# Layer 0's update written token by token from tile 7 on, its sum turned through DRAM

**Profile.** The page is one execution under the profiler, slowest core; times in us unless marked ns, Lnnn a source line. Parts: engine busy times, 40 slices in busy tenths (PEclk is TensorE's granted clock), DMA queues, the critical chain, the costliest instruction groups (busy, mean ns, idle before and its releaser), DMA issues.

```text
span 532.3 us, 9378 instructions
## 1 busy us (share of the span) xinstructions
PE 521.4 (98%) x3500; PEld 478.2 (90%) x3500; DVE 326.7 (61%) x829; ACT 210.6 (40%) x493; POOL 173.1 (33%) x162
## 2 busy tenths in 40 slices
PE   5999999999999999999999999999999999999997
PEld 5888899998999999899998989999898999989897
DVE  4888676655567665556765555685555667555321
ACT  3646433425344242525424353443435334343211
POOL 6462222434331343422234342223433223341100
PEclk9899999999999999999999999999999999999999
DMA  8933523444332444433244433324443333421101
GB/s 330 321 102 98 154 89 89 129 129 129 89 116 77 107 128 129 115 99 107 68 129 129 129 109 97 104 79 129 128 123 99 101 102 94 129 89 41 41 40 41
DMA packets 30865, 60.42 MB, mean 114 GB/s; under 512 B 4316, under 2 KB 20060, under 8 KB 30820
## 3 DMA queue, kind: packets, MB, share of 16 engines
q1 hardware_dynamic: 24144, 38.81, 24.0%
q0 software_dynamic: 6656, 20.98, 13.5%
q10 hardware_dynamic: 20, 0.03, 0.0%
HBM read 43.02 MB, written 16.78 MB: 112 GB/s over the span
## 4 chain that ended last, share of the span: by engine, by line
PE 88%; DVE 7%; ACT 2%; issue 1%; POOL 1%; DMA 0%; ACTq 0%; DVEq 0%
PE o_bank L469 70%; PE o_bank L482 8%; PE x_bank L388 4%; PE b_bank L370 3%; DVE a_raw L746 1%; DVE x_bank L728 1%; PE b_bank L358 1%; DVE w_lo L703 1%; DVE x_lo L703 1%; ACT bx_pair L617 1%; DMA ids<-in_itok_B_dram 0%; PE o_bank L458 0%; PE o_bank L358 0%; DVE top_no L806 0%; POOL a_in L274 0%
## 5 line engine op out<-in xcount | busy, mean ns | idle before, releaser
L469 PE MATMUL o_bank<-w_hi,x_hi 128*128 128x512 f32 (+1 forms) x744 | 257.0, 345 | 0.0
L469 PE MATMUL o_bank<-w_lo,x_hi 128*128 128x512 f32 (+1 forms) x744 | 251.4, 338 | 0.0
L469 PE MATMUL o_bank<-w_hi,x_lo 128*128 128x512 f32 (+1 forms) x744 | 251.3, 338 | 0.0
L299 POOL TENSOR_TENSOR a_t<-a_raw,a_t 64x1024 fp32r<-64x1024 f32 x30 | 72.1, 2402 | 282.7 <-ACT a_t L590 282.7
L469 PEld LDWEIGHTS o_bank<-w_hi,x_hi 128*128 128x128 f32 x744 | 141.0, 189 | 12.2 <-issue 3.0
L469 PEld LDWEIGHTS o_bank<-w_hi,x_lo 128*128 128x128 f32 x744 | 139.8, 188 | 10.2
L469 PEld LDWEIGHTS o_bank<-w_lo,x_hi 128*128 128x128 f32 x744 | 140.2, 188 | 8.9
L599 ACT COPY xt<-x_bank 128x512 f32<-128x512 f32 x64 | 37.6, 587 | 122.6 <-DVE x_bank L728 119.6
L728 DVE STREAM_TRANSPOSE x_bank<-x_in 128x512 f32<-128x512 f32 x60 | 68.4, 1186 | 0.0
L274 POOL DMA_INDIRECT a_in<-in_L_cond_A_dram,a_run x64 | 60.9, 951 | 19.2 <-issue 19.1
L746 DVE STREAM_TRANSPOSE a_raw<-a_in 128x1024 f32<-128x1024 f32 x32 | 63.5, 1985 | 0.0
(11 more groups left out here) (102 smaller groups left out, 486.0 us busy)
## 6 DMA issues: line engine op xcount, KB each, us to landing
out_dram<-out_sb SPq DMA_DIRECT2D x31, 512.0 KB, 2.9
x_in<-in_x_dram SPq DMA_DIRECT2D x120, 128.0 KB, 3.5
w_in<-in_L_cond_W_dram SPq DMA_DIRECT2D x6, 512.0 KB, 8.7
x_in<-in_x_dram SPq DMA_DIRECT2D x2, 512.0 KB, 3.3
out_sb<-in_L_cond_W_dram SPq DMA_DIRECT2D x2, 512.0 KB, 15.1
a_in<-in_L_cond_A_dram,a_run POOLq DMA_INDIRECT x64, 3.4
w_in<-in_L_cond_A_dram SPq DMA_DIRECT2D x1, 512.0 KB, 4.4
b_in<-in_L_cond_B_dram,b_run POOLq DMA_INDIRECT x32, 2.9
```

The lines of the kernel that those rows point to most:

```text
L299: nc.gpsimd.tensor_tensor(lower, a_raw[Q:P, :], lower.bitcast(F32), ALU.subtract).then_inc(a_lo_ready, 1)
L469: mm = pe.matmul(O[part][:, 0:hi - lo], xs[:, n % 2, c, :], w[:, c, lo:hi], start=(k == 0), stop=(k == K3 - 1), skip_group_check=True)
```

**Timings so far.**

| | before |
|---|---|
| time, median of 3 runs | 536.3 us (536.14 to 536.48) |
| time of the profiled execution | 534.09 us |
| its span | 532.3 us |
| granted TensorE clock, mean | 0.994 |
| TensorE busy (PE) | 521.4 us, 98% |
| VectorE busy (DVE) | 326.7 us, 61% |
| ScalarE busy (ACT) | 210.6 us, 40% |
| GpSimd busy (POOL) | 173.1 us, 33% |
| moved by DMA | 60.42 MB, 114 GB/s on average |

**Reference program.**

```python
# layer 0: adapter a = itok_B_4_50[b], A (64, 1024, 16), B (64, 16, 1024)
Bx  = einsum('bni,bri->bnr', x, B[a])
x   = x + einsum('bnr,bor->bno', Bx, A[a])
# layer 1: W (1024, 1024), Wr (8, 1024), A (8, 16, 1024), B (8, 1024, 16)
base   = einsum('btd,od->bto', x, W)
logits = einsum('btd,ed->bte', x, Wr) + 5.0 * one_hot(itok_B_0_7)[:, None, :]
topw, topi = top_k(logits, 2)
gates  = sum(one_hot(topi) * softmax(topw)[..., None], axis=-2)
h      = einsum('btd,erd->bter', x, A)
x      = x + base + 2.0 * einsum('bter,bte,eor->bto', h, gates, B)
```

**Modification.** From tile K = 7 on, layer 0's update is a product with tokens on the partitions. The rows of x are loaded as they lie in memory and put into the two banks `XB` by ScalarE (`x_put_part`); `make_x1` adds the update to them in two matmuls of 512 columns, with `bx_t` now the stationary operand. ScalarE copies x1 to SBUF, a DMA stores it in DRAM, four DMAs load it back with its feature quarters on the four partition groups, and VectorE turns it in blocks of 32 x 32 (`turn_x1_half`) into the SBUF tile `x1_t`, from which the high and low parts are taken. VectorE turns x for `make_bx` straight into `xt`, with no copy by ScalarE. `make_x1` runs two tiles ahead of its layer 1. `a_raw` and `a_t` get a second buffer and x four; `make_bx` moves from the even to the odd steps, `turn_gated` behind the whole second part, and the order of VectorE, ScalarE and GpSimd is set by the helper functions of the new diff. Tiles 0 to 6 keep the old form.

```diff
+    XS = 4
+    K = 7
...
+    x1_dram = nc.dram_tensor("x1_dram", [2, P, D], F32, kind="Internal").ap()
...
-        x_in = sb("x_in", [P, 2, G, F])
...
-        a_raw = sb("a_raw", [P, D])
+        a_raw = sb("a_raw", [P, 2, D])
         b_raw = sb("b_raw", [P, 2, C, SQ])
-        a_t = sb("a_t", [P, D], F32R)
+        a_t = sb("a_t", [P, 2, D], F32R)
...
+        x1_sb = w_in[:, 0, :]
+        x1_q = w_in[:, 1, :].rearrange("p (g f) -> p g f", g=G)
+        x1_t = w_in[:, 2, :].rearrange("p (k m) -> p k m", k=C)
+        xn = [w_in[:, 3 + k, :] for k in range(2)]
...
+        XB = X[1]
...
@@ -180,11 +192,74 @@
 
             if n == 1:
                 return (2,)
-            return tuple(m for m in (n + 1, n + 2) if n % 2 == 0 and m < T)
+            if n < K - 2:
+                return (n + 1, n + 2) if n % 2 == 0 else ()
+            return tuple(m for m in (n + 2, n + 3) if n % 2 == 1 and m < T)
...
+        def a_tiles(n):
+
+            if n < K - 4:
+                return (n + 2,)
+            if n == K - 4:
+                return (n + 2, n + 3)
+            return tuple(m for m in (n + 3,) if m < T)
+
+        def b_tiles(n):
+
+            if n == 1:
+                return (3, 4)
+            if n < K - 3:
+                return (n + 3,)
+            if n == K - 3:
+                return (n + 3, n + 4)
+            return tuple(m for m in (n + 4,) if m < T)
+
+        def turned(n):
+
+            if n % 2 == 1 or n < K - 3:
+                return ()
+            return tuple(m for m in (n + 3, n + 4) if m < T)
+
+        def old_turned(n):
+
+            return (3, 4) if n == 1 else (n + 3,) if n + 3 < K else ()
...
+        def wait_used(eng, m):
+
+            if m < K:
+                eng.wait_ge(l0_psum, HB * (m + 1))
+            else:
+                eng.wait_ge(x1_psum, HB * (m - K + 1))
...
-            for n in range(-2, T):
-                if n < 0:
-                    sp.wait_ge(x_psum, HB * (n + 3))
-                    load_x(sp, n + 4)
-                elif n + 4 < T:
-                    sp.wait_ge(xT_ready, HB * (n + 1))
-                    load_x(sp, n + 4)
-                if 0 <= n < T - 1:
+            def reload_x(m):
+                if m < XS + 2:
+                    sp.wait_ge(x_psum, HB * (m - XS + 1))
+                elif m - XS < K:
+                    sp.wait_ge(xT_ready, HB * (m - XS - 1))
+                else:
+                    sp.wait_ge(t1_ready, HB * (m - XS - K + 1))
+                load_x(sp, m)
+
+            def load_rows(m):
+                j = m - K
+                if j > 1:
+                    sp.wait_ge(x_put, HB * (j - 1))
+                sp.dma_start(xn[j % 2], x_rows[m * P:(m + 1) * P, :]).then_inc(xn_loaded[j % 2], 16)
+
+            def turn_x1(m):
+                j = m - K
+                sp.wait_ge(x1_copied, HB * (j + 1))
+                sp.dma_start(x1_dram[j % 2], x1_sb).then_inc(x1_stored, 16)
+                sp.wait_ge(x1_stored, 16 * (j + 1))
+                if j > 0:
+                    sp.wait_ge(x1t_ready, HB * j)
+                rows = x1_dram[j % 2].rearrange("(g i) d -> i g d", i=SQ)
+                for c in range(NQ):
+                    sp.dma_start(x1_q[c * SQ:(c + 1) * SQ, :, :],
+                                 rows[:, :, c * F:(c + 1) * F]).then_inc(x1q_loaded, 16)
+
+            for m in range(2):
+                sp.wait_ge(x_psum, HB * (m + 1))
+                load_x(sp, m + 2)
+
+            for n in range(T):
+                for m in x_tiles(n):
+                    reload_x(m)
+                if K <= n + 4 < T:
+                    load_rows(n + 4)
+                if K <= n + 2 < T:
+                    turn_x1(n + 2)
+                if n < T - 1:
                     for k in range(NP):
                         sp.wait_ge(out_ready[k], n + 1)
                     sp.dma_start(out_rows[n * P:(n + 1) * P, :], out_sb[:, n % 2, :]).then_inc(out_stored[n % 2], 16)
...
+            reload_a(3)
+            pool.wait_ge(a_lo_ready, 3)
+            reload_b(4)
+            reload_a(4)
+
+            for m in range(3, T):
+                last_b = m + 2 if m > K else m if m == K - 1 else m + 1
+                last_a = m if m == K - 1 else m + 1
+                a_lo_part(m, min(last_b, T - 1), min(last_a, T - 1))
+                pool.wait_ge(a_lo_ready, m + 1)
+                for b in b_loads(m):
+                    reload_b(b)
+                for a in a_loads(m):
+                    reload_a(a)
 
         @block.tensor
...
@@ -361,7 +481,10 @@
             def make_bx(m):
 
                 pe.wait_ge(bT_ready, m + 1)
-                pe.wait_ge(xt_ready, HB * (m + 1))
+                if m < K:
+                    pe.wait_ge(xt_ready, HB * (m + 1))
+                else:
+                    pe.wait_ge(t1_ready, HB * (m - K + 1))
                 if m == 0:
                     pe.wait_ge(wr_lo_ready, 1)
                 for r in range(C // NQ):
@@ -385,9 +508,18 @@
                 for h in range(HB):
                     for c in range(CB):
                         d = (h * CB + c) * P
-                        mm = pe.matmul(X[m % 2][h][:, c * P:(c + 1) * P], a_t[:, d:d + P], bx_t[:, m % 2, :],
+                        mm = pe.matmul(X[m % 2][h][:, c * P:(c + 1) * P], a_t[:, m % 2, d:d + P], bx_t[:, m % 2, :],
                                        start=False, stop=True, skip_group_check=True)
                     mm.then_inc(l0_psum, 1)
+
+            def make_x1(m):
+                j = m - K
+                pe.wait_ge(bx_step, bx_count(m + 1))
+                pe.wait_ge(a_lo_ready, m + 1)
+                for h in range(HB):
+                    pe.wait_ge(x_put, HB * j + h + 1)
+                    pe.matmul(XB[h][:, :], bx_t[:, m % 2, :], a_t[:, m % 2, h * BANK:(h + 1) * BANK],
+                              start=False, stop=True, skip_group_check=True).then_inc(x1_psum, 1)
 
             def turn_chunks(dst, rows, h):
                 for c in range(CB):
@@ -551,11 +683,12 @@
                     make_bx(m)
                 pe.wait_ge(x1_lo_ready, HB * (n + 1))
                 make_part(n, 0, 0, K3).then_inc(h_psum, 1)
-                if n + 1 < T:
+                if n + 1 < K:
                     add_l0(n + 1)
-                make_part(n, 1, 0, 18)
+                if K <= n + 2 < T:
+                    make_x1(n + 2)
+                make_part(n, 1, 0, K3)
                 turn_gated(n)
-                make_part(n, 1, 18, K3)
                 make_part(n, 2, 0, 12)
                 pe.wait_ge(gt_ready, 2 * (n + 1))
                 add_lora(0)
...
@@ -585,9 +718,9 @@
 
             def a_hi_part(m):
                 act.wait_ge(aT_ready, m + 1)
-                if m > 0:
-                    act.wait_ge(l0_psum, HB * m)
-                nc.scalar.copy(a_t[:, :], a_raw[:, :]).then_inc(a_hi_ready, 1)
+                if m > 1:
+                    wait_used(act, m - 2)
+                nc.scalar.copy(a_t[:, m % 2, :], a_raw[:, m % 2, :]).then_inc(a_hi_ready, 1)
 
             def xt_half(m, h):
                 if m > 1:
@@ -620,8 +753,31 @@
             def x1_hi_half(m, h):
                 if m >= 2:
                     act.wait_ge(o_psum, NP * (m - 1))
-                act.wait_ge(l0_psum, HB * m + h + 1)
-                nc.scalar.copy(x1_hi[:, m % 2, chunks(h), :], bank_chunks(X[m % 2][h])).then_inc(x1_hi_ready, 1)
+                if m < K:
+                    act.wait_ge(l0_psum, HB * m + h + 1)
+                    src = bank_chunks(X[m % 2][h])
+                else:
+                    act.wait_ge(x1t_ready, HB * (m - K) + h + 1)
+                    src = x1_t[:, chunks(h), :]
+                nc.scalar.copy(x1_hi[:, m % 2, chunks(h), :], src).then_inc(x1_hi_ready, 1)
+
+            def x_put_part(m):
+                j = m - K
+                act.wait_ge(xn_loaded[j % 2], 16 * (j // 2 + 1))
+                if j == 0:
+                    act.wait_ge(x1_lo_ready, HB * (K - 1))
+                for h in range(HB):
+                    if j > 0:
+                        act.wait_ge(x1_copied, HB * (j - 1) + h + 1)
+                    nc.scalar.copy(XB[h][:, :], xn[j % 2][:, h * BANK:(h + 1) * BANK]).then_inc(x_put, 1)
+
+            def x1_copy_part(m):
+                j = m - K
+                if j > 0:
+                    act.wait_ge(x1_stored, 16 * j)
+                for h in range(HB):
+                    act.wait_ge(x1_psum, HB * j + h + 1)
+                    nc.scalar.copy(x1_sb[:, h * BANK:(h + 1) * BANK], XB[h][:, :]).then_inc(x1_copied, 1)
 
             def x1_hi_part(m):
                 for h in range(HB):
@@ -686,16 +842,32 @@
                     pair_part(m)
                 if n == 1:
                     a_hi_part(2)
-                    xt_part(3)
+                if n == K - 4:
+                    a_hi_part(n + 2)
+                if n % 2 == 0 and n >= K - 1:
+                    for m in a_tiles(n):
+                        a_hi_part(m)
```

(168 more changed lines are left out.)

**Effect.** Run time went down by 1.6%.

| | before | after |
|---|---|---|
| time, median | 536.22 us (4 runs, 535.64 to 536.48) | 527.5 us (4 runs, 527.05 to 528.46) |
| ratio to before, 95% interval | | 0.9841 (0.9824 to 0.9858) |
| time of the profiled execution | 534.09 us | 527.19 us |
| its span | 532.3 us | 525.4 us |
| moved by DMA | 60.42 MB | 99.76 MB |

The kernel is 8.7 us faster, 1.6%. The page of the kernel after, its part on busy time: us (share of the span) xinstructions. It answers to the earlier trace rows.

A forecast was written before the change was run, and what follows sets the result against it. TensorE, busy for 98% of the span, was taken to bound the kernel. From 536.3 us, 9.5 us less for the update and 0.5 us allowed for stalls gave 527.3 us, range 524 to 535.

The forecast's parts named there:

- the main term: Layer 0's update on TensorE, two matmuls (0.46 us) for eight (0.84 us): 0.38 us back in each of 25 tiles, 9.5 us.
- nothing else is taken from TensorE or given to it: TensorE's work outside the update stays the same; the turn of the gated rows only moves behind the second part.
- 0.5 us for stalls: Allowance of 0.5 us in all for stalls, given because VectorE's order gets tight.
- about 380 us: VectorE's busy time, predicted to rise from 327 us to about 380 of 527 us, 72%.
- a transpose into SBUF takes 1.0 us a half: VectorE's added turns of x1, two a tile in 25 tiles: rather 50 us than 59 us.
- The tight place that was named: VectorE, by program order, turns the second B of a pair just as `make_bx` asks for it.
- The trip through DRAM: Store and reload of x1: nearly a whole tile of time available, where such transfers land in 3.5 us.
- The other side: VectorE turns late for make_bx or x1's low half; TensorE waits 0.6 us (542 us) to 1.0 us (552 us) a tile; slower 0.11.

**Why the prediction was right, and where two of its terms missed.**

**The main cause.** The kernel is faster because layer 0's update of 25 tiles takes TensorE two matmuls of 512 columns (0.46 us) in place of eight of 128 (0.84 us). With the update alone cut into eight matmuls again, everything else of the change kept, the kernel took 538.3 us, beside 535.9 us for the kernel before and 527.5 us for the changed one. TensorE is the engine that sets the end, so the difference goes straight into the time. The rest of the change, with its new order of work and the way through DRAM, brings no gain on balance: with the eight matmuls it is 2.4 us slower than the kernel before.

**The forecast held**: 527.3 us was predicted and 527.5 us measured. The size of the main term was a little low. A gain of 0.38 us a tile, 9.5 us in all, was predicted from the distance of starts. Below, step n is the time from the first matmul of part 0 of tile n to that of tile n + 1. Against a kernel before in which only the turn of the gated rows stands later, steps of the new form are 0.43 us shorter: the matmuls behind the update also follow each other sooner (the 24 of the part behind it take 3.52 us and not 3.57). 25 tiles make 10.8 us.

**First miss: that nothing else is taken from TensorE or given to it, because the turn of the gated rows only moves.** Put behind the whole second part in the kernel before, alone, the turn of the gated rows brought 1.8 us (534.05 against 535.88 us). About 0.9 us of it is one wait in tile 1, where VectorE's gated rows had come late, and about 0.03 us a tile is the rest. Put back behind 18 matmuls in the changed kernel it cost 2.8 us by the medians (530.3 us, of four executions from 528.7 to 533.4). In the slowest of them, which was traced, TensorE waited 6.5 us for the gated rows in place of 2.1 us. Whether the place is worth more in the loaded kernel isn't shown. A move that changes no work changes how late another engine may be.

**Second miss: 0.5 us for stalls.** The traces show 4.7 us, in four steps. Around the changeover step 4 took 17.11 us where its work takes 16.13; step 5 took 16.98 where 15.12 and one more update of 0.46 make 15.58; step 7 took 15.58 where the pattern has 14.69. That is 3.3 us. Step 28 took 16.65 us, where the pattern's 15.71 less one of two `make_bx` (0.45) make 15.26: 1.4 us. With the changeover put at tile 15 the long steps 4 and 5 became steps 12 and 13, step 28 stayed long, and in place of step 7 step 14 was long, by another wait (told below, with the loads).

In step 5 the reason can be read. Timeline of VectorE and ScalarE in the kernel after, at its start:

```profile
108.11 1.24 DVE L925 STREAM_TRANSPOSE b_raw<-b_in 128x256 f32<-128x256 f32 x2
109.26 2.02 DVE L935 STREAM_TRANSPOSE a_raw<-a_in 128x1024 f32<-128x1024 f32 x1
...
111.31 1.05 ACT L723 CAST a_t<-a_raw 128x1024 fp32r<-128x1024 f32 x1 [3.53 <-DVE a_raw L935]
112.27 0.42 ACT L797 COPY out_sb<-o_bank 128x328 f32<-128x328 f32 x1
...
112.59 1.11 ACT L772 COPY x_bank<-w_in 128x512 f32<-128x512 f32 x2
113.72 0.55 ACT L743 COPY bx_swap<-b_bank 64x128 f32<-64x128 f32 x2
```

`make_bx` for tiles 7 and 8, which forms layer 0's inner values, was done when part 0 of tile 5 began, at 110.51 us, but ScalarE copied its result only at 113.72: ahead of it in ScalarE's order stood the high part of A, which waited for VectorE's extra transposes, and the first put of x. In the steady new form the copy begins 0.1 us after `make_bx` (296.21 against 296.08 us in the kernel after). VectorE's chain then ended at 122.2 us, and the turn of the gated rows came 0.8 us late. Steps 4 and 7 are different. In step 4 VectorE started the copy of the turned gated rows 1.04 us after its last work, when the turn (start 103.40 us) was long done. In step 7 ScalarE started the copy for layer 0 1.83 us after `make_bx` was done at 143.18 us, 1.7 us later than in the steady form; it had been idle for 2.30 us. The trace names nothing in the kernel as the releaser. The timeline of the kernel after:

```profile
105.42 0.29 DVE L1021 CAST gt_hi<-b_bank 128x128 fp32r<-128x128 f32 x1 [1.04 <-remote]
```

```profile
145.01 0.54 ACT L743 COPY bx_swap<-b_bank 64x128 f32<-64x128 f32 x2 [2.30 <-remote]
```

What makes these pauses, and the one of 2.2 us in step 28, was not isolated and stays open. Shown is that steps 4 and 5 follow the changeover when it is moved, and that step 28 doesn't; why step 7 is long in the changed kernel alone isn't shown.

**The sum closes.** Over the loop's 30 steps: 10.8 us gained by the update in 25 tiles, 1.1 us in step 1 and 0.03 x 29 = 0.9 us by the late turn, 4.7 us lost in the four long steps; 8.1 us, and the traces show 471.25 - 463.23 = 8.0. The two missed terms, 2.0 us more gained and 4.2 us more lost, set off each other and the 1.3 us by which the main term was low. That the forecast lies within 0.2 us of the measured time is therefore chance; what the runs bear out is the main term.

**The loads beside TensorE.** VectorE was put at about 380 us and has 382.2, in part by luck, since the guess that a transpose into SBUF takes 1.0 us a half was wrong: 1.19 us measured for x1 and 1.16 for x, as into PSUM before (1.19); the 1.0 came from a transpose with another layout. The turns of x1 are busy for 58.5 us and not 50, while VectorE as a whole gained 55.5 us. The tight place that was named, VectorE turning B just as `make_bx` asks, cost nothing in the trace of the changed kernel: the pair of `make_bx` took 1.01 us before and after. But it is as tight as was feared. In four kernels close to the changed one (the update in eight or in four matmuls, the turn early, the changeover at tile 15) VectorE held a low part of x1 for 2.8 to 2.9 us (0.68 else) two steps behind the first long step of the changeover, and TensorE then waited there once, for 1.1 to 1.3 us, for the second B. The trip through DRAM and 39 MB more of traffic cost nothing that a steady step shows: VectorE was idle for 0.1 us in all ahead of the 50 turns of x1.

**The other side**, 0.6 us or more of waiting for VectorE in every tile, didn't come: long waits appeared in four steps of 30. With the turn early again, they came in more steps, so it was not far.

**What to carry to other kernels.**

On an engine that sets the end, count matmuls and not only columns: an update in 128-column pieces cost TensorE 0.105 us a piece, nearly twice what its columns cost in wide ones, and 256 columns a piece were already enough to get it back (528.2 us against 527.5, which the spread doesn't tell apart). So choose which operand is stationary such that the other one is wide, and pay for the turned layout on engines that have time. When an engine's busy share goes from 61% to 73%, as VectorE's did here, price the changeover between two schedules and every place where TensorE asks it for something: placing one such request later was worth 1.8 us in the kernel before and, roughly, 2.8 us in the loaded one.

**What the runs showed of the hardware that was not expected.**

A matmul of 128 columns and one of 256 columns, both with 128 stationary columns, start 0.105 and 0.12 us after each other; one of 512 starts 0.23 us after. In-order engines pause now and then at fixed places of a program: VectorE held a two-element copy for 2.2 us (0.17 us else) at step 28 in the changed kernel and likewise in the ones with eight and with four matmuls, with the changeover at tile 15 and, for 1.87 us, with the early turn, whatever the time at which it came (469 to 480 us). In the start the same copy took 2.0 to 2.3 us once in four of the seven traces (1.97 us in the kernel before) and 0.17 us in the others. The low part of x1 that took 2.8 to 2.9 us in place of 0.68 is likewise the same instruction in the kernels with eight and with four matmuls and with the early turn, and it moved from step 6 to step 14 with the changeover; in the changed kernel it took no longer than else. No run here tells why.
